# Head scores in four quadrants over two PSUM banks, with new orders of the pipeline's parts

## What was changed

The banks `b0` and `b1` become halves of one tensor of 1024 columns. `b_scores` writes heads 0 to 3 to `b0` and heads 4 to 7 to `b1`, and in each group of four products the pairs of input rows and output rows are all four combinations of the lower and the upper 64. The maxima are one reduction over both halves, and the exponentials read both. Since the upper heads' output rows are swapped, `b_values` reads the columns of `b_PT` in another order. Besides, the orders of all the parts of all five engines are new, in the loop, before it and after it; waits are adapted to them (some that became superfluous in the loop are made for the straight lists alone, some the other way round, and a helper `edge_batch` does this for `ln_nmr`). The `fill` and `drain` lists are left out of the diff below but for their first lines.

```diff
@@ -77,8 +77,10 @@
         def sem(name):
             return ctx.enter_context(nc.semaphore(name))
 
-        bank = [ctx.enter_context(nc.psum_tensor(f"bank{i}", [P, 512], F32)) for i in range(8)]
-        bA, b0, b1, b2, c0, c1, d0, d1 = bank
+        bank = [ctx.enter_context(nc.psum_tensor(f"bank{i}", [P, 512], F32)) for i in range(6)]
+        bA, b2, c0, c1, d0, d1 = bank
+        b01 = ctx.enter_context(nc.psum_tensor("bank_b01", [P, 1024], F32))
+        b0, b1 = b01[:, 0:512], b01[:, 512:1024]
 
 
         ident = sb("ident", [P, P])
...
@@ -286,14 +293,14 @@
                 sp.dma_start(out_rows[bass.ds(t * TOK, TOK), :], y[i][:, :]).then_inc(y_out[i], 16)
 
             fill(sp, [
-                (0, load), (1, load), (0, first), (0, late), (2, load), (3, load), (4, load), (0, load1), (1, load1),
-                (2, load1), (5, load), (6, load), (3, load1), (0, store), (7, load), (4, load1), (1, store),
+                (0, load), (0, first), (0, late), (1, load), (2, load), (3, load), (0, load1), (4, load), (5, load),
+                (1, load1), (2, load1), (3, load1), (6, load), (0, store), (7, load), (4, load1), (1, store),
                 (8, load), (5, load1), (2, store)])
             run(sp, [
                 (-1, load), (2, load1), (5, store)])
             drain(sp, [
-                (-4, load1), (-1, load), (-3, load1), (-7, store), (-6, store), (-2, load1), (-1, load1), (-5, store),
-                (-4, store), (-3, store), (-2, store), (-1, store)])
+                (-1, load), (-4, load1), (-3, load1), (-7, store), (-6, store), (-5, store), (-2, load1), (-4, store),
+                (-1, load1), (-3, store), (-2, store), (-1, store)])
             for i in range(2):
                 sp.wait_ge(y_out[i], 16 * (TILES // 2))
 
...
-                (5, rstd_x3), (4, c_bias_add), (2, b_vprod), (0, a_bias), (1, ln_pow), (2, z_prod)])
+                (5, c_bias_add), (3, b_vprod), (1, a_bias), (2, ln_pow), (3, z_prod), (5, rstd_x3)])
...
-                need(act, "c_S0", t)
+                need(act, "c_S1", t)
...
-                    last = nc.scalar.activation(b_E[:, g * SEQ:(g + 1) * SEQ], b0[:, g * SEQ:(g + 1) * SEQ], ACT.Exp,
+                    last = nc.scalar.activation(b_E[:, g * SEQ:(g + 1) * SEQ], (b0, b1)[g // 4][:, g % 4 * SEQ:(g % 4 + 1) * SEQ], ACT.Exp,
...
+                    edge(act, free, t)
...
-                (2, b_qs), (2, b_ks), (0, a_norm), (5, d_xt), (4, c_exps0), (2, b_exp), (4, c_exps1), (2, b_pt),
-                (1, a_pt), (4, c_pt0), (3, z_t), (4, c_pt1), (5, d_tanh), (2, b_os), (4, c_ot), (0, a_xt),
-                (1, b_norm), (3, c_norm), (1, b_xt), (0, a_qkvs), (3, c_xt), (1, b_gxs), (5, d_gt), (1, b_tanh),
-                (3, c_masks), (3, c_qs), (3, c_vs), (0, a_exp)])
+                (0, a_norm), (2, b_ks), (3, c_masks), (1, a_pt), (5, d_xt), (4, c_exps0), (2, b_exp), (4, c_exps1),
+                (2, b_pt), (4, c_pt0), (3, z_t), (4, c_pt1), (5, d_tanh), (2, b_os), (4, c_ot), (0, a_xt),
+                (1, b_norm), (3, c_norm), (1, b_xt), (3, c_xt), (0, a_qkvs), (1, b_gxs), (5, d_gt), (3, c_qs),
+                (3, c_vs), (0, a_exp), (1, b_tanh), (1, b_qs)])
...
             def a_turn(t, i):
-                need(pe, "a_xn", t + 1)
-                edge(pe, "a_x1", t)
+                edge(pe, "a_xn", t + 1)
+                pe.wait_ge(x_in[i], tile_dmas(t, i))
+                need(pe, "a_x1", t)
...
             def b_scores(t, i):
-                for e in ("b_Q", "b_K"):
-                    need(pe, e, t + 1)
+                edge(pe, "b_Q", t + 1)
+                need(pe, "b_K", t + 1)
                 gate(pe, "pe")
-                for j in range(J0):
+                for j in range(J0 // 2):
                     for b in range(2):
                         toks = slice(b * SEQ, (b + 1) * SEQ)
-                        for hh in range(2):
-                            rows = slice(64 * hh, 64 * hh + 64)
-                            last = mm(b0[rows, (2 * j + b) * SEQ:(2 * j + b + 1) * SEQ],
-                                      b_Q[rows, j, toks], b_K[rows, j, toks])
+                        at = slice((2 * j + b) * SEQ, (2 * j + b + 1) * SEQ)
+                        for half, bk in enumerate((b0, b1)):
+                            for hh in range(2):
+                                rows, out = slice(64 * hh, 64 * hh + 64), slice(64 * (hh ^ half), 64 * (hh ^ half) + 64)
+                                jj = j + half * (J0 // 2)
+                                last = mm(bk[out, at], b_Q[rows, jj, toks], b_K[rows, jj, toks])
                 sig(last, "b_S")
...
-                for e in ("c_KM", "c_ng", "c_V1"):
+                edge(pe, "c_ng", t + 1)
+                for e in ("c_KM", "c_V1"):
...
-                        last = mm((b0, b2)[h // 4][rows, at:at + DH + 1], b_PT[rows, h * SEQ:(h + 1) * SEQ],
+                        col = (h ^ (h // 4)) * SEQ
+                        last = mm((b0, b2)[h // 4][rows, at:at + DH + 1], b_PT[rows, col:col + SEQ],
...
-                (0, first), (0, a_turn), (0, a_proj), (0, a_scores), (0, a_turnp), (0, a_mix), (1, a_turn),
-                (0, late_sums), (1, a_proj), (0, b_turn), (0, b_gatevals), (0, b_keys), (0, b_queries), (1, a_scores),
...
+                (0, a_turn), (0, first), (0, a_proj), (0, a_scores), (0, a_turnp), (0, a_mix), (0, late_sums),
+                (0, b_turn), (1, a_turn), (0, b_gatevals), (0, b_keys), (0, b_queries), (1, a_proj), (1, a_scores),
...
-                (4, c_turnp0), (3, z_turn), (4, c_turnp1), (1, a_mix), (3, z_down), (4, c_values), (2, b_values),
-                (4, c_turno), (0, a_turn), (4, c_down), (1, b_turn), (0, a_proj), (3, c_turn), (1, b_gatevals),
-                (5, d_turng), (0, a_scores), (3, c_proj), (1, b_queries), (1, b_keys), (3, c_scores), (4, d_turn),
-                (5, d_down), (1, b_scores), (0, a_turnp), (4, d_hidden), (1, b_turnp)])
+                (5, d_hidden), (2, b_turnp), (4, c_turnp0), (3, z_turn), (4, c_turnp1), (3, z_down), (4, c_values),
+                (2, b_values), (0, a_turn), (4, c_turno), (4, c_down), (1, b_turn), (0, a_proj), (3, c_turn),
+                (1, b_gatevals), (3, c_proj), (5, d_turng), (0, a_scores), (1, b_queries), (1, b_keys), (3, c_scores),
+                (0, a_turnp), (4, d_turn), (0, a_mix), (5, d_down), (1, b_scores)])
...
-            b_groups = b0[:, :].rearrange("p (g k) -> p g k", g=8)
+            b_groups = b01[:, :].rearrange("p (a x) -> p a x", a=2)[:, :, 0:256].rearrange("p a (g k) -> p a g k", g=4)
 
             def b_maxes(t, i):
                 need(dve, "b_S", t + 1)
-                sig(v.tensor_reduce(b_max[:, :], b_groups, AX, ALU.max, negate=True), "b_max")
+                sig(v.tensor_reduce(b_max[:, :].rearrange("p (a g) -> p a g", a=2), b_groups, AX, ALU.max, negate=True), "b_max")
...
-                (2, b_maxes), (4, c_max1), (3, z_sum), (2, b_vsum), (3, z_end), (-1, bn_x), (1, a_end), (3, bn_x2),
-                (4, c_recips), (1, bn_x1), (3, aggr_x2), (-1, aggr_x), (1, aggr_x1), (4, c_normalise), (1, ln_vareps),
-                (5, d_silu), (2, b_recips), (1, ln_negmean), (2, b_coef), (5, d_gabsmax), (5, d_grsc), (4, c_end),
-                (4, bn_x3), (5, d_grcp), (5, d_gscale), (4, aggr_x3), (4, vareps_x3), (1, b_compare), (0, a_max),
-                (1, b_ranks), (3, c_spread), (1, b_masks), (4, d_norm), (1, b_vgates), (4, d_absmax), (4, d_rsc),
-                (4, d_rcp), (4, d_scale), (4, d_unscale), (3, c_max0), (0, a_recip), (5, d_gcoef), (5, d_end)])
+                (3, z_end), (-1, bn_x), (1, a_end), (3, bn_x2), (1, bn_x1), (-1, aggr_x), (3, aggr_x2), (1, aggr_x1),
+                (4, c_recips), (1, ln_vareps), (4, c_normalise), (2, b_recips), (1, ln_negmean), (2, b_coef),
+                (5, d_silu), (4, c_end), (4, bn_x3), (5, d_gabsmax), (4, aggr_x3), (5, d_grsc), (4, vareps_x3),
+                (5, d_grcp), (5, d_gcoef), (5, d_gscale), (3, c_spread), (1, b_compare), (0, a_max), (1, b_ranks),
+                (1, b_masks), (4, d_norm), (1, b_vgates), (4, d_absmax), (4, d_rsc), (4, d_rcp), (4, d_scale),
+                (4, d_unscale), (3, c_max0), (0, a_recip), (5, d_end), (1, b_maxes), (3, c_max1), (2, z_sum),
+                (1, b_vsum)])
```

More of the change, by code:

```diff
@@ L200, in need_each, with edge_batch @@
                     need(eng, event(s), t + off + more)
+        def edge_batch(eng, name, batches):
+            if isinstance(batches, int):
+                need_batch(eng, name, batches)
         def gate(eng, name):
@@ L523, in _ @@
[L523 to L537, removed]
+                (0, a_norm), (0, a_xt), (0, a_qkvs), (0, a_exp), (0, a_pt), (1, a_norm), (0, b_norm), (0, b_xt),
@@ new lines, in _ @@
+                (2, a_norm), (0, b_gxs), (1, a_xt), (0, b_ks), (0, b_tanh), (1, a_qkvs), (1, a_exp), (0, b_qs),
+                (1, a_pt), (2, a_xt), (0, b_exp), (0, b_pt), (2, a_qkvs), (0, b_os), (1, b_norm), (1, b_xt),
```

(93 more changed lines are left out.)

208 lines of the change are left out of this document (97 added, 111 removed).

## The computation

```python
x = x + _L0_xattn_ref(_layernorm(x), ctx, ctx, ...)     # a: one head of 128
x = x + _L0_ffn_ref(_layernorm(x), Wq, Wk, Ws, Wd, Wv, Wo)  # b: 8 heads of 64, with experts
x = x + _L1_xattn_ref(_layernorm(x), ctx, ctx, mask, ...)   # c: 16 heads of 8
x = x + _L1_ffn_ref(_layernorm(x), w1, conv_w, conv_b, w2)  # d: quantised, hidden 512

# inside _L0_ffn_ref, b = 128, t = 64, h = 8, dh = 64, 5 experts of which 2 are selected
q = (x @ Wq).reshape(b, t, h, dh).transpose(0, 2, 1, 3)
k = (x @ Wk).reshape(b, t, h, dh).transpose(0, 2, 1, 3)
wv = _topk_mask(x @ Ws, 2) * jax.nn.sigmoid(x @ Ws)
v = jnp.einsum('bthe,btek->bhtk', wv, jnp.einsum('btd,edk->btek', x, Wv))
scores = jnp.einsum('bhid,bhjd->bhij', q * scale, k)
probs = jax.nn.softmax(scores, axis=-1)
attn = jnp.einsum('bhij,bhjd->bihd', probs, v)
out = jnp.einsum('bthe,bthk,ekd->btd', _topk_mask(x @ Wd, 2), attn, Wo)
```

## Baseline

| | |
|---|---|
| median of 3 runs | 1305.44 us (1304.34 to 1305.7) |
| the profiled execution | 1305.55 us, span 1303.8 us |
| TensorE matmul busy | 1173.4 us, 90% |
| VectorE busy | 1123.0 us, 86% |
| ScalarE busy | 1000.3 us, 77% |
| GpSimd busy | 731.3 us, 56% |
| chain that ended last | PE 50%, ACT 33%, DVE 7%, issue 5%, POOL 3% |
| mean granted TensorE clock | 0.985 of full speed |

### Its profile

How to read it: one execution, slowest core, us unless ns; L and a number is a source line. 1 busy time by engine, 2 the same in 40 slices (tenths; PEclk the granted TensorE clock), 3 DMA queues, 4 the chain that set the end, 5 groups by cost and what they waited for, 6 DMA issues and landing times.

```text
span 1303.8 us, 36624 instructions
## 1 busy us (share of the span) xinstructions
PE 1173.4 (90%) x12884; PEld 868.2 (67%) x12884; DVE 1123.0 (86%) x3503; ACT 1000.3 (77%) x3586; POOL 731.3 (56%) x404
## 2 busy tenths in 40 slices
PE   4789999999999999999999999999999999999976
PEld 3566766766766676676676667667667676766652
DVE  4588998998889899889889989988988998998873
ACT  2478878788788888878878887787887888887762
POOL 2556556655655655665565565566556556556530
PEclk9899999999999999999999999999999999999996
DMA  3000000000000000000000000000000000000000
GB/s 85 16 8 18 10 17 16 8 16 16 8 16 16 12 12 16 16 8 16 16 10 14 16 16 9 16 16 8 16 16 8 16 16 14 10 16 14 8 6 7
DMA packets 45100, 19.73 MB, mean 15 GB/s; under 512 B 9541, under 2 KB 44679, under 8 KB 45066
## 3 DMA queue, kind: packets, MB, share of 16 engines
q1 hardware_dynamic: 44202, 19.03, 5.3%
q10 hardware_dynamic: 864, 0.26, 0.1%
HBM read 15.08 MB, written 4.19 MB: 15 GB/s over the span
## 4 chain that ended last, share of the span: by engine, by line
PE 50%; ACT 33%; DVE 7%; issue 5%; POOL 3%; SPq 0%; DMA 0%; DVEq 0%; POOLq 0%
PE bank L599 39%; ACT c_E L474 15%; PE bank L602 11%; ACT b_E L458 8%; ACT d_XP L383 3%; ACT b_PT L383 2%; POOL ln_r L330 2%; ACT b_O L383 1%; ACT b_xn L510 1%; DVE ln_mv L934 1%; ACT c_OT L383 1%; DVE b_cmp L970 1%; DVE ln_n L946 0%; DVE bank L1088 0%; DVE b_cmp L971 0%
## 5 line engine op out<-in xcount | busy, mean ns | idle before, releaser
L352 POOL TENSOR_TENSOR z_P<-b_O,b_cf 128x2560 f32<-128x2560 f32 x64 | 290.8, 4543 | 25.1 <-DVE b_cf L1027 25.1
L344 POOL TENSOR_TENSOR b_VP<-b_wv,b_GX 128x2560 f32<-128x2560 f32 x64 | 286.7, 4479 | 31.7 <-DVE b_wv L987 31.7
L336 POOL TENSOR_TENSOR a_xb<-xin,a_bv 128x128 f32<-128x128 f32 x64 | 29.1, 455 | 393.9 <-DVE x L962 393.9
L474 ACT ACTIVATE c_E<-bank,c_max 128x64 f32<-128x64 f32 x1024 | 233.6, 419 | 0.6 <-DVE c_max L998 0.6
L599 PE MATMUL bank<-W1K,d_XP 128*128 128x512 f32 x384 | 185.6, 620 | 0.0
L383 ACT ACTIVATE b_O<-bank 128x260 f32<-128x260 f32 x128 | 42.6, 384 | 135.0 <-PE bank L599 135.0
L599 PEld LDWEIGHTS bank<-W1K,d_XP 128*128 128x128 f32 x384 | 69.1, 193 | 78.1 <-issue 78.1
L458 ACT ACTIVATE b_E<-bank,b_max 128x64 f32<-128x64 f32 x512 | 116.7, 417 | 1.4 <-DVE b_max L993 1.2
L330 POOL TENSOR_TENSOR ln_r<-ln_v,halfneg 128x3 f32<-128x3 f32 x68 | 59.0, 868 | 83.9 <-DVE ln_v L941 80.0
L1005 DVE TENSOR_TENSOR z<-z_P 128x1280 f32<-128x1280 f32 x64 | 102.8, 1606 | 0.3 <-POOL z_P L352 0.3
L998 DVE TENSOR_REDUCE c_max<-bank 128x8 f32<-128x512 f32 x128 | 87.3, 684 | 10.6 <-PE bank L599 10.6
(11 more groups left out here) (172 smaller groups left out, 3394.5 us busy)
## 6 DMA issues: line engine op xcount, KB each, us to landing
cin<-ctx_dram SPq DMA_DIRECT2D x128, 64.0 KB, 1.9
xin<-x_dram SPq DMA_DIRECT2D x64, 64.0 KB, 1.8
out_dram<-y SPq DMA_DIRECT2D x64, 64.0 KB, 1.6
mrow<-mask_dram SPq DMA_DIRECT2D x64, 4.1 KB
m_wk<-m_wk_dram SPq DMA_DIRECT2D x1, 256.0 KB, 2.9
m_wq<-m_wq_dram SPq DMA_DIRECT2D x1, 256.0 KB, 3.1
w1raw<-w_dram SPq DMA_DIRECT2D x1, 256.0 KB
w2raw<-w_dram SPq DMA_DIRECT2D x1, 256.0 KB
```

What stands on the lines that cost most here:

```text
L344: sig(nc.gpsimd.tensor_tensor(b_VP[:, :, :, :], g, v, ALU.mult), "b_VP")
L352: sig(nc.gpsimd.tensor_tensor(z_P[:, :, :, :], a, c, ALU.mult), "z_ZP")
L474: last = nc.scalar.activation(c_E[:, h, g % J4, g // J4, :], bk[:, g * SEQ:(g + 1) * SEQ], ACT.Exp, bias=c_max[:, h, g:g + 1])
```

## Timing with the edit

The kernel now needs 2.1% more time.

The kernel after takes 1330.66 us (median of 4 runs, 1329.34 to 1331.32), the kernel before 1305.57 us (median of 4 runs; three lie between 1304.34 and 1305.70 us, the fourth took 1640.9 us). The recorded ratio is 1.0206, interval 1.0181 to 1.0231; the two medians divide to 1.0192. It is 25 us slower; the forecast was 1301 us with a range from 1286 to 1313 us.

A forecast was written before the change was run, and what follows sets the result against it. TensorE was taken as nearly full, its longest stall, before z_Z, ended by ScalarE's fixed train. 1305.4 us before, 0 for the loop and -4 us for the ends gave 1301 us, range 1286 to 1313 us.

The forecast's parts named there:

- The loop order costs 0.00 us a tile, give or take 0.15 us: In the loop: 0.00 us expected for each of 54 loop tiles, give or take 0.15 us, or 8 us in all.
- The transpose of a_P ahead of that of d_q: In the loop on TensorE: this order was to delay ScalarE's train of exponentials by about 0.17 us.
- The a_PT copy taken from behind b_PT: In the stretch behind the copy of b_PT: without the a_PT copy, about 0.16 us was to be saved.
- a_mix was to fill a stall at no cost: On TensorE: a_mix moved from before z_down, leaving a wait for z_ZT there and filling part of the z_Z stall.
- the late maxima: b_scores behind a_turnp and a_mix: maxima 0.45 us later, b_exp waits; 0.15 us a tile lost, 8 us; 1313 us without end gain.
- The scores: On TensorE: four quadrants save about 0.05 us, perhaps 0.3 us; the train stays as long and the z_Z stall grows.
- The ends: First and last steps: a tenth of TensorE's 42 us idle there, 4 us, taken as the gain, an estimate.

## Review

### Why the prediction was wrong

**The main cause of the 25 us: the loop's tile grew from 19.17 to 19.52 us, 18.8 of the 23.7 us that the span grew by, and the largest part of that is that the exponentials of b_E now wait for the maxima of the 8-head scores.** Nearly all of the growth lies between the c scores and the transposes of z_Z, a stretch that went from 7.58 to 7.89 us in the mean while the rest of a tile stayed at 11.60 and 11.63 us. The stretch has four parts. ScalarE's train of exponentials starts 2.08 instead of 1.94 us behind the c scores (+0.14 us). In it b_E starts 1.79 instead of 1.58 us behind c_E (+0.21 us). From there to the copy of b_PT it is 3.15 us in both, and from this copy to the transposes of z_Z 0.86 instead of 0.91 us (-0.05 us).

The +0.21 us has its cause in the new order of the loop. ScalarE's copies of c_ng and a_PT and TensorE's a_mix now stand ahead of the 8-head scores, which start 616.10 - 613.73 = 2.37 us behind the start of the c scores instead of 605.64 - 604.13 = 1.51 us. In the mean they end 0.35 us later, although they are shorter. With a_turnp, a_mix and the a_PT copy put back to their old places and all else new, b_E started 1.57 us behind c_E, a tile took 19.37 us, and the kernel took 1322.1 us: 8 us of the 25 came back. This is the largest part that a run has isolated.

**The rest of the loss is not a sum of parts.** A second chain lies close below the first: ScalarE's b_GX and b_th, VectorE's comparisons and masks, d_q, and the transpose that starts ScalarE's train. With only the copy of the mask, c_ng, put back the kernel took 1329.5 us: b_E waited 0.16 us less, and the train started 0.14 us later, since c_ng then stood ahead of b_th. With it put back besides a_turnp, a_mix and a_PT it took 1332.0 us, more than without. With VectorE's order put back, alone or besides those three, no gain is shown: 1330.4 us and 1327.9 us, with 19.47 and 19.42 us a tile.

In the second chain VectorE's b_mask takes 0.20 us, or 0.48 us when GpSimd's c_xb holds it up: in 11 of 53 tiles before, in 51 of 52 after. It delays the train where that chain ends last. With the old order in the loop of all engines and the rest new, the kernel took 1325.5 us and 19.42 us a tile, with b_mask long in 47 of 52 tiles. In the kernel before and in that one alike the train starts 1.88 us behind the c scores if b_mask is short, and 2.15 to 2.17 us if it is long. The (47/52 - 11/53) x 0.28 = 0.19 us are an estimate of what the holding costs there, of 19.42 - 19.17 = 0.25 us; another 0.05 us lies between b_PT and z_Z. Which loosened wait, or which shift at the loop's entry, settles whether c_xb comes first, no run has tried. Nor does the holding explain every slow tile: with VectorE's order put back b_mask never took over 0.27 us, and a tile still took 19.42 to 19.47 us.

**"The loop order costs 0.00 us a tile, give or take 0.15 us" is the step that failed.** A tile measured +0.35 us. The sum behind the 0.00 us had three terms. The transpose of a_P ahead of that of d_q, with what follows from it, was to delay the train by 0.17 us; the train starts 0.14 us later, though with a_P's transpose put back (and a_mix and a_PT with it) it still starts 2.05 us behind the c scores, 0.03 us earlier, so that most of the delay belongs to the second chain. The a_PT copy taken from behind b_PT was to give 0.16 us back; the stretch there is 0.05 us shorter. And a_mix was to fill a stall at no cost, although the scores, the maxima and b_E hang behind it: this term was put at nothing in the sum and measured 0.21 us, the c_ng copy ahead of it included. I had left out that copy of c_ng, 0.31 us, which waits for the c scores and now stands between them and a_PT.

The slower way that I had named, the late maxima, is the one that happened. Its delay was forecast well, 0.45 us against 0.35 us measured. Its 0.15 us a tile is by chance the net amount that came back when it was undone (19.52 - 19.37 us), but it was taken as the whole loss of a tile, which is 0.35 us. Of the lateness hardly any was free: in the kernel before b_E started 0.06 us behind the end of the maxima, in the kernel after, where it waits for them, 0.04 us.

That the old order of the loop brought back only 0.10 of the 0.35 us says besides that part of the loss lay in no term of the sum: it comes with the waits and the first and last lists, which were new as well.

**The scores: the conclusion held, the price did not.** I expected 0.05 to 0.3 us from four quadrants, because instructions with 18 columns cost nearly as much as those with 64. They saved 1.15 - 0.69 = 0.46 us a tile: 22 ns an instruction instead of 36 ns. The Trainium skill, in TensorEngine Tiling (Array Packing), section Key Properties, says that different tiles of the array can load weights and multiply in parallel; the trace agrees in that the same 32 instructions take 0.69 us over four quadrants and 1.15 us over two. That none of it shortens the kernel was forecast and is shown: with the scores alone changed the kernel took 1305.1 us beside 1305.2 us, and the stall before z_Z grew from 0.59 to 1.00 us.

**The ends: -4 us expected, +5 us measured** (1.2 us ahead of the loop's first measured tile, 3.8 us behind its last). TensorE's first product came earlier, at 8.71 instead of 9.24 us, but from 30 to 60 us the granted clock was 0.56, 0.67 and 0.57 in the three slices of 10 us, against 0.83, 0.92 and 0.74 before. What the lower clock cost there was not isolated. The idle time of TensorE was no measure of what another order could win. Which part of the end lists costs the 3.8 us was not tried.

### What to carry to other kernels

Where several engines work through fixed lists, look for every chain that ends within a few tenths of a microsecond of the longest; a part moved to fill a stall is free only if nothing that the train waits for stands behind it. A new order is one whole: with parts of it put back the kernel took from 8.5 us less to 14.4 us more than with all of it new. Before a part is moved ahead of another, read from the trace how long the result of the other lies ready before it is used; here it was some 0.03 us. Time saved on a busy engine (0.46 us of 19.1 us a tile) is worth nothing while another engine's fixed train ends the stall behind it.

### What the runs showed of the hardware

- VectorE's small tensor_scalar b_mask (128x80, float32, SBUF to SBUF) takes 0.20 us alone. When GpSimd's c_xb (128x128, 0.46 us) holds it up, it ends 0.04 to 0.07 us behind the end of c_xb, wherever it started: 0.01 to 0.07 us behind the start of c_xb it took 0.45 to 0.50 us, with VectorE's order put back it started 0.25 to 0.28 us behind and took 0.24 to 0.27 us, and 0.58 to 0.61 us behind, after the end of c_xb, it took 0.19 us. With c_xb moved behind b_VP the mean was 202 ns, against 475 ns in the kernel after.
- When b_mask is not held, c_xb is the longer one, 0.53 to 0.55 us instead of 0.46 us. The recorded starts don't tell the two cases apart. In the kernel before, b_mask started at 622.23 us, 0.02 us behind c_xb, and took 0.20 us, and c_xb 0.54 us. In the kernel after it started at 612.61 us, 0.03 us behind c_xb at 612.58 us, and took 0.48 us. So something within some hundredths of a microsecond decides 0.28 us of b_mask.
- The Trainium skill, in SBUF — State Buffer, section Who interferes with whom, says that VectorE in a two-port mode and GpSimd share a port pair as an exclusive lock, and that whoever issues first holds it for its whole instruction. By that rule the loser waits for the end of c_xb at 613.04 us; the trace agrees, as b_mask ends at 613.09 us. That the first to issue wins is not shown by the trace, as c_xb has the earlier recorded start in both cases.
- The race also moves the kernel before by itself: its profile has tiles of 19.09 to 19.14 us with a short b_mask and of 19.38 to 19.39 us with a long one. Its median was 1303.9, 1305.2 and 1310.8 us beside the three groups of runs; whether b_mask is the reason no trace of those runs shows.
- Four quadrants in turn over two banks bring 64x64x64 products from 36 to 22 ns an instruction. No run separates the quadrants from the second bank.
